# Transposed attention scores in three fp32r passes instead of one fp32 product, a new order in W2, and aggregated variances

## What was changed

The changed kernel takes the fp32 product of `kst` and `q` apart into three fp32r products that add into the same banks: `ksth` with `qr`, `kstl` with `qr`, and `ksth` with `ql`. `qr`, the rounded q, existed already for the row maxima; in steps with both `front` and `f` it is now written by one ScalarE instruction instead of two of VectorE. `ql = q - qr` and `kstl = kst - ksth` are new and made by GpSimd. In steps with both `f` and `front`, W2 runs as tile 0 hi, tile 2 hi, tile 0 lo, tile 1, tile 2 lo, tile 3, instead of tile after tile. The layer norms' mean and variance come from four `bn_aggr` and two small operations, instead of six small ones. `wk8` moves into a part of `e`.

```diff
@@ TensorE, scores_transposed
                 for g in range(4):
                     if t and g % 2 == 0:
                         pe.wait_ge(s_e, at(b, NJ * 4, j * 4 + g // 2 + 1))
-                    nc.tensor.matmul(ps[:, 2 + g, :], kst[quarter(g), :], q[quarter(g), t, :], start=True, stop=False)
+                    nc.tensor.matmul(ps[:, 2 + g, :], ksth[quarter(g), :], qr[quarter(g), t, :], start=True, stop=False)
+                for g in range(4):
+                    nc.tensor.matmul(ps[:, 2 + g, :], kstl[quarter(g), :], qr[quarter(g), t, :], start=False, stop=False)
+                pe.wait_ge(s_ql, at(b, NJ * KD, j * KD + t + 1))
+                for g in range(4):
+                    nc.tensor.matmul(ps[:, 2 + g, :], ksth[quarter(g), :], ql[quarter(g), t, :], start=False, stop=False)
@@ TensorE, step
-                if f and front:
-                    w2_tiles(*f, (0, 1, 2, 3))
-                elif f:
+                if f:
 
                     w2_product(*f, 0, "hi")
                     w2_product(*f, 2, "hi")
                     w2_product(*f, 0, "lo")
                     w2_tiles(*f, (1,))
                     w2_product(*f, 2, "lo")
+                if f and front:
+                    w2_tiles(*f, (3,))
@@ ScalarE
+            def q_round(b, j):
+                act.wait_ge(s_q, at(b, NJ * KD, (j + 1) * KD))
+                nc.scalar.activation(qr[:, :, :], q[:, :, :], ACT.Copy).then_inc(s_qr, 1)
...
                 if after and f:
                     layernorm1_apply(*after)
+                if front and f:
+                    q_round(*front)
                 if n:
                     pv_copy(*n)
@@ VectorE, variance
-                v.tensor_tensor(su, st[:, :, 0, :], st[:, :, 1, :], ALU.add)
-                v.tensor_tensor(dm, st[:, :, 0, 1], st[:, :, 1, 1], ALU.subtract).then_inc(s_halves, 1)
-                dve.wait_ge(s_halves, count)
-                v.tensor_scalar(mu, su[:, :, 1], 0.5 * sign, None, ALU.mult)
-                v.tensor_scalar(va, su[:, :, 2], 1.0 / D, EPS, ALU.mult, ALU.add)
-                v.scalar_tensor_tensor(out=vb, in0=dm, scalar=0.25, in1=dm, op0=ALU.mult, op1=ALU.mult).then_inc(s_parts, 1)
+                for k in tiles:
+                    a = v.bn_aggr(ln[1][:, k, :], ln[0][:, k].rearrange("p a c -> p (a c)"))
+                a.then_inc(s_parts, 1)
                 dve.wait_ge(s_parts, count)
-                v.tensor_tensor(ve, va, vb, ALU.add).then_inc(s_var, 1)
+                v.tensor_scalar(ln[3][:, t], ln[1][:, t, 0], sign, None, ALU.mult)
+                v.tensor_scalar(ln[6][:, t], ln[1][:, t, 1], EPS, None, ALU.add).then_inc(s_var, 1)
@@ VectorE, step
-                if front:
+                if front and not f:
                     q_round(*front)
@@ GpSimd, operands
-                g.tensor_tensor(kst[:, :].rearrange("p (h s) -> p h s", h=2), krep[:, bass.ds(b, 1), :].broadcast_to([P, 2, SK]),
-                                cst[:, C_D2:C_D2 + 2 * SK].rearrange("p (h s) -> p h s", h=2), ALU.mult).then_inc(s_km, 1)
+                for keys in (kst, ksth):
+                    g.tensor_tensor(keys[:, :].rearrange("p (h s) -> p h s", h=2), krep[:, bass.ds(b, 1), :].broadcast_to([P, 2, SK]),
+                                    cst[:, C_D2:C_D2 + 2 * SK].rearrange("p (h s) -> p h s", h=2), ALU.mult).then_inc(s_kr, 1)
+                pool.wait_ge(s_kr, 2 * (b + 1))
+                g.tensor_tensor(kstl[:, :], kst[:, :], ksth[:, :].bitcast(F32), ALU.subtract).then_inc(s_km, 1)
@@ GpSimd
+            def q_lo(b, j):
+                pool.wait_ge(s_qr, at(b, NJ, j + 1))
+                for c in range(KD):
+                    g.tensor_tensor(ql[:, c, :], q[:, c, :], qr[:, c, :].bitcast(F32), ALU.subtract).then_inc(s_ql, 1)
@@ GpSimd, step
                 if after:
                     rstd1(*after)
+                if front and not f:
+                    q_lo(*front)
...
                 if n:
                     rstd2(*n)
+                if front and f:
+
+                    pool.wait_ge(s_nm, at(front[0], NJ, front[1] + 1))
+                    q_lo(*front)
                 if not front and f:
                     last_x1_beta()
                 if f:
                     rstd(ln3, s_ln3v, s_ln3r, at(f[0], NJ, f[1] + 1))
```

More of the change, by code:

```diff
@@ L116, in layer_program @@
         wk = sb("wk", [P, KD, DK])
-        wk8 = sb("wk8", [P, KD, P])
         wv = sb("wv", [P, KD, DK])
@@ L133, in layer_program @@
         kmx = sb("kmx", [P, 4 * SK], F32R)
-        kst = sb("kst", [P, 2 * SK])
+        kst, ksth, kstl = sb("kst", [P, 2 * SK]), sb("ksth", [P, 2 * SK], F32R), sb("kstl", [P, 2 * SK], F32R)
         vd = sb("vd", [P, 2 * DK])
         def ln_buffers(n):
-            return (sb(f"st{n}", [P, NT, 2, 3]), sb(f"su{n}", [P, NT, 3]), sb(f"dm{n}", [P, NT]), sb(f"mu{n}", [P, NT]),
+            return (sb(f"st{n}", [P, NT, 2, 3]), sb(f"su{n}", [P, NT, 2]), sb(f"dm{n}", [P, NT]), sb(f"mu{n}", [P, NT]),
                     sb(f"va{n}", [P, NT]), sb(f"vb{n}", [P, NT]), sb(f"ve{n}", [P, NT]), sb(f"rs{n}", [P, NT]))
@@ L151, in layer_program @@
         q = sb("q", [P, KD, CH])
-        qr = sb("qr", [P, KD, CH], F32R)
+        qr, ql = sb("qr", [P, KD, CH], F32R), sb("ql", [P, KD, CH], F32R)
         mx = sb("mx", [P, NT, H])
@@ L159, in layer_program @@
         ctxT = e[:, 2:4, :].rearrange("p c (b a s) -> p c b a s", b=B, a=2)
+        wk8 = e[:, 4, 0:KD * P].rearrange("p (k n) -> p k n", k=KD)
         rD = sb("rD", [P, P])
@@ L216, in layer_program @@
         s_km = sem("score_operands_built")
-        s_ln1s, s_ln1h, s_ln1p = sem("ln1_stats"), sem("ln1_halves"), sem("ln1_var_parts")
+        s_ln1s, s_ln1p = sem("ln1_stats"), sem("ln1_mean_and_var")
         s_ln1v, s_ln1r, s_ln1b, s_ln1 = sem("ln1_var"), sem("ln1_rstd"), sem("ln1_bias"), sem("ln1_done")
-        s_ln2s, s_ln2h, s_ln2p = sem("ln2_stats"), sem("ln2_halves"), sem("ln2_var_parts")
+        s_ln2s, s_ln2p = sem("ln2_stats"), sem("ln2_mean_and_var")
         s_ln2v, s_ln2r, s_ln2b, s_ln2 = sem("ln2_var"), sem("ln2_rstd"), sem("ln2_bias"), sem("ln2_done")
-        s_ln3s, s_ln3h, s_ln3p = sem("ln3_stats"), sem("ln3_halves"), sem("ln3_var_parts")
+        s_ln3s, s_ln3p = sem("ln3_stats"), sem("ln3_mean_and_var")
         s_ln3v, s_ln3r, s_ln3 = sem("ln3_var"), sem("ln3_rstd"), sem("ln3_done")
@@ L226, in layer_program @@
         s_xTp, s_xTh, s_xTl = sem("xT_in_psum"), sem("xT_hi"), sem("xT_lo")
-        s_qp, s_q, s_qr = sem("q_in_psum"), sem("q_copied"), sem("q_rounded")
+        s_qp, s_q, s_qr, s_ql = sem("q_in_psum"), sem("q_copied"), sem("q_rounded"), sem("q_remainder")
+        s_kr = sem("keys_rounded_and_whole")
         s_sn, s_mx = sem("scores_for_max"), sem("max_taken")
@@ L1143, in variance @@
                 t = slice(tiles[0], tiles[-1] + 1)
-                st = ln[0][:, t]
-                su, dm, mu, va, vb, ve = [buffer[:, t] for buffer in ln[1:7]]
-                s_stats, s_halves, s_parts, s_var = sems
+                s_stats, s_parts, s_var = sems
                 dve.wait_ge(s_stats, stats_count)
-                v.tensor_tensor(su, st[:, :, 0, :], st[:, :, 1, :], ALU.add)
-                v.tensor_tensor(dm, st[:, :, 0, 1], st[:, :, 1, 1], ALU.subtract).then_inc(s_halves, 1)
-                dve.wait_ge(s_halves, count)
-                v.tensor_scalar(mu, su[:, :, 1], 0.5 * sign, None, ALU.mult)
-                v.tensor_scalar(va, su[:, :, 2], 1.0 / D, EPS, ALU.mult, ALU.add)
-                v.scalar_tensor_tensor(out=vb, in0=dm, scalar=0.25, in1=dm, op0=ALU.mult, op1=ALU.mult).then_inc(s_parts, 1)
+                for k in tiles:
+                    a = v.bn_aggr(ln[1][:, k, :], ln[0][:, k].rearrange("p a c -> p (a c)"))
+                a.then_inc(s_parts, 1)
                 dve.wait_ge(s_parts, count)
-                v.tensor_tensor(ve, va, vb, ALU.add).then_inc(s_var, 1)
+                v.tensor_scalar(ln[3][:, t], ln[1][:, t, 0], sign, None, ALU.mult)
+                v.tensor_scalar(ln[6][:, t], ln[1][:, t, 1], EPS, None, ALU.add).then_inc(s_var, 1)
             def stats(src, ln, sems, count, sign=1.0):
@@ L1169, in layernorm1_stats @@
                 dve.wait_ge(s_x[j], at(b, 16, 16))
-                stats(lambda k: xin[:, j, k, :], ln1, (s_ln1s, s_ln1h, s_ln1p, s_ln1v), c, -1.0)
+                stats(lambda k: xin[:, j, k, :], ln1, (s_ln1s, s_ln1p, s_ln1v), c, -1.0)
                 dve.wait_ge(s_m[j], at(b, 16, 16))
@@ L1232, in x1_stats @@
                 if half:
-                    variance(ln2, (s_ln2s, s_ln2h, s_ln2p, s_ln2v), c, 2 * c, -1.0)
+                    variance(ln2, (s_ln2s, s_ln2p, s_ln2v), c, 2 * c, -1.0)
             def mix(b, j, last, sems):
@@ L1340, in residual_stats @@
                 if half:
-                    variance(ln3, (s_ln3s, s_ln3h, s_ln3p, s_ln3v), c, 2 * c)
+                    variance(ln3, (s_ln3s, s_ln3p, s_ln3v), c, 2 * c)
             def tail_variance(i, stats, sign=1.0):
```

## What the kernel has to compute

```python
def attention(query, key, value, mask, Wq, bq, Wk, bk, Wv, bv, Wo, bo):   # query = layernorm(x)
    q, k, v = query @ Wq + bq, key @ Wk + bk, value @ Wv + bv       # q: 256 wide; k, v: 16 wide, shared
    q = q.reshape(b, s, 16, 16).transpose(0, 2, 1, 3)
    scores = einsum('bhqd,bkd->bhqk', q, k) / sqrt(16)
    scores = where(mask == 0, -1e9, scores)
    o = einsum('bhqk,bkd->bhqd', softmax(scores), v)
    return o.transpose(0, 2, 1, 3).reshape(b, s, 256) @ Wo + bo

def ffn(x, mix_kernel, W1, b1, W2, b2, Wo1, bo1, Wo2, bo2, gamma, beta):  # x = layernorm(x after attention)
    xm = mix_kernel[0] * x[s - 1] + mix_kernel[1] * x[s] + mix_kernel[2] * x[s + 1]
    h = einsum('bsd,pdm->bspm', xm, W1) + b1                        # 9 paths of 64
    paths = einsum('bspm,pmd->bspd', h, W2) + b2
    idx = argmax(tanh(xm @ Wo1 + bo1) @ Wo2 + bo2)                  # one path for each position
    return layernorm(x + paths[idx], gamma, beta)

x = x + attention(layernorm(x), ctx, ctx, mask, ...)
x = x + ffn(layernorm(x), ...)
```

## The kernel as it stood

| | before |
|---|---|
| median of three timed runs | 339.88 us (339.84 to 340.29) |
| the profiled execution's own time | 341.15 us |
| its span | 339.3 us |
| granted TensorE clock, mean | 0.986 of full speed |
| TensorE (PE) busy | 306.1 us, 90% |
| VectorE (DVE) busy | 269.8 us, 80% |
| GpSimd (POOL) busy | 194.1 us, 57% |
| ScalarE (ACT) busy | 178.8 us, 53% |

### Its profile

How to read it: one execution, slowest core, us unless ns; L and a number is a source line. 1 busy time by engine, 2 the same in 40 slices (tenths; PEclk the granted TensorE clock), 3 DMA queues, 4 the chain that set the end, 5 groups by cost and what they waited for, 6 DMA issues and landing times. The chain is left out here.

```text
span 339.3 us, 7009 instructions
## 1 busy us (share of the span) xinstructions
PE 306.1 (90%) x2700; PEld 224.0 (66%) x2700; DVE 269.8 (80%) x620; ACT 178.8 (53%) x279; POOL 194.1 (57%) x235
## 2 busy tenths in 40 slices
PE   1688978779899999999999999999999999899991
PEld 1563355365578766795778766795779578766891
DVE  2786698898769797989789797979598868495876
ACT  1354715814861686537842777357462655356620
POOL 0264001493196289925895299827884597519554
PEclk9999699999999999999999999999999999999998
DMA  7942200002002001200120010000100010001003
GB/s 218 231 103 68 77 2 1 2 1 79 3 6 74 2 2 62 77 3 0 65 65 16 0 63 2 2 0 3 64 2 1 0 65 2 0 2 43 22 0 124
DMA packets 20586, 13.14 MB, mean 39 GB/s; under 512 B 10113, under 2 KB 20426, under 8 KB 20554
## 3 DMA queue, kind: packets, MB, share of 16 engines
q1 hardware_dynamic: 18914, 12.14, 11.9%
q10 hardware_dynamic: 1640, 0.57, 0.7%
HBM read 8.51 MB, written 4.19 MB: 37 GB/s over the span
## 5 line engine op out<-in xcount | busy, mean ns | idle before, releaser
L1507 POOL TENSOR_TENSOR rs<-ve,halfneg 128x4 f32<-128x4 f32 x22 | 25.1, 1142 | 80.7 <-DVE ve L1155 80.7
L894 ACT ACTIVATE e<-ps 128x1024 f32<-128x1024 f32 x32 | 31.1, 1023 | 17.6 <-PE ps L577 17.6
L1192 DVE TENSOR_REDUCE mx<-ps 128x16 f32<-128x1024 f32 x32 | 38.0, 1214 | 0.3 <-PE ps L545 0.3
L1595 POOL TENSOR_TENSOR hml<-hs,hmh 128x512 fp32r<-128x512 f32 x28 | 35.0, 1277 | 5.3 <-ACT hmh L956 5.3
L700 PE MATMUL ps<-w2h,hmh 128*128 128x256 f32 (+1 forms) x140 | 35.6, 289 | 0.0
L701 PE MATMUL ps<-w2l,hmh 128*128 128x256 f32 (+1 forms) x140 | 34.6, 283 | 0.0
L946 ACT ACTIVATE hs<-ps,b1s 128x512 f32<-128x512 f32 x28 | 19.3, 689 | 23.4 <-PE ps L452 23.4
L613 PE MATMUL ps<-wo,osb 128*128 128x256 f32 x128 | 31.4, 391 | 0.0
L1312 DVE TENSOR_TENSOR hs<-hs,ps 128x512 f32<-128x512 f32 x28 | 18.5, 681 | 15.7 <-PE ps L680 15.7
L919 ACT ACTIVATE xh<-x,vb,rs 128x256 f32<-128x256 f32 x24 | 12.5, 590 | 33.0 <-POOL vb L1520 33.0
L1560 POOL TENSOR_TENSOR y<-xh2f,gms 128x256 f32<-128x256 f32 x24 | 20.4, 878 | 15.9 <-DVE xh2f L1164 15.9
(11 more groups left out here) (169 smaller groups left out, 772.5 us busy)
## 6 DMA issues: line engine op xcount, KB each, us to landing
xin<-in_x SPq DMA_DIRECT2D x8, 512.0 KB, 3.8
out<-y SPq DMA_DIRECT2D x6, 512.0 KB, 2.8
min_<-in_mask_Bx1xSxS_ik SPq DMA_DIRECT2D x8, 128.0 KB, 4.0
hs<-in_L_ffn_W SPq DMA_DIRECT2D x2, 288.0 KB
hs<-in_L_ffn_W SPq DMA_DIRECT2D x1, 512.0 KB
out<-y SPq DMA_DIRECT2D x2, 256.0 KB, 2.1
out<-xin SPq DMA_DIRECT2D x2, 256.0 KB, 2.3
cst<-in_constants SPq DMA_DIRECT2D x1, 384.0 KB, 6.6
```

The source lines that it names most:

```text
L894: nc.scalar.activation(e[:, 2 * i:2 * i + 2, :], ps[:, bank:bank + 2, :], ACT.Exp).then_inc(s_e, 1)
L1192: v.tensor_reduce(mx[:, k, :].rearrange("p (a h) -> p a h", a=2), ps[:, bank:bank + 2, :].rearrange("p a (h s) -> p a h s", s=SK), AX.X, A ...
L1507: g.tensor_tensor(ln[7][:, :], ln[6][:, :], halfneg[:, :], ALU.pow).then_inc(s_r, 1)
L1595: g.tensor_tensor(L.lo(m, r), L.selected(m, r), L.hi(m, r).bitcast(F32), ALU.subtract).then_inc(L.s_hl, 1)
```

## Timing with the edit

The kernel needs nearly the same time, 0.41% less.

The changed kernel takes 338.45 us (median; 336.57 to 340.90), the kernel before 339.34 us beside it (338.62 to 341.46). The ratio is 0.9959, with a 95% interval of 0.9939 to 0.9978: about 1.4 us faster by the ratio, although the two medians lie only 0.9 us apart. That is inside the forecast range, at half or less of the 3 us that were forecast. On another chip the ratio was 0.9945 (0.9920 to 0.9969).

A forecast was written before the change was run, and what follows sets the result against it. TensorE was taken to bound the kernel; cheaper scores at 16 sites save 1.8 to 4.3 us, 3 us expected, and all other terms are about zero. Forecast: 336.9 us, between 334.3 and 340.0.

The forecast's parts named there:

- the relief of VectorE: Full steps: rounding q on ScalarE takes near 1 us off VectorE, which mostly waits for TensorE there; no gain counted.
- Three passes are cheaper than one fp32 product: Transposed scores on TensorE: 0.8 to 0.96 us a site instead of 1.07, saving 1.8 to 4.3 us over 16.
- took something off because in the first steps TensorE would wait for exponentials instead: First three steps, without feed-forward work: part of the scores' saving turns into waits for exponentials, so 3 us expected.
- TensorE bounds the full steps, so its saving is the kernel's saving: Full steps: TensorE busy 35.67 of 36 us, VectorE 31.32, so only a score site's cost on TensorE counts.
- Moving the rounding and aggregating the variances is worth about zero: Rounding on ScalarE delays a copy that has slack; variance operations cost about the same either way, worth about zero.
- The new W2 order: W2 products on TensorE: the order removes no wait that TensorE has today; worth about zero.
- The remainders cost nothing: GpSimd, idle from 185.85 to 191.06: two subtractions of about 1.3 us fit before the scores at 191.17; no cost.
- The strongest way to a slower kernel: Transposed scores: weight loads don't hide, about 0.4 us a pass, 1.2 us replace 1.07, kernel 342 us; slower 0.13.

## Looking back

### Why the prediction was right or wrong

The main cause of the 0.4% is a sum of two parts of opposite sign. The cheaper score products and the relief of VectorE together shorten the kernel behind the first steps (from the third chunk's transposed scores to the end) by 4.56 us (262.57 to 258.01). GpSimd's new remainder of q, which in the first steps (up to those scores) runs beside VectorE's inversion of the softmax denominators or pushes other GpSimd work there, gives a good part of it back: TensorE waits longer, and more often runs at a lower clock. Without that remainder in the first steps, and although six score sites went back to fp32, the kernel took 336.21 us, a ratio of 0.9919 (0.9893 to 0.9945) instead of 0.9959 (0.9939 to 0.9978).

That the time fell inside the forecast range is in part luck. The 3 us of gain were to come from the scores alone, and with the scores alone the kernel was slower than before. What brought the time into the range were two terms that the prediction had at zero, the relief of VectorE and the remainder, with opposite signs.

**Three passes are cheaper than one fp32 product: right.** The forecast was 0.8 to 0.96 us a site instead of 1.07; the trace has 0.90 (190.47 to 191.37). Over 16 sites that is 2.7 us of TensorE's time. It was taken from bf16 products of the same shape and from short fp32r products, both in the profile, and that reading holds. The forecast also took something off because in the first steps TensorE would wait for exponentials instead; these waits in front of the scores grew from 1.2 to 1.6 us.

**TensorE bounds the full steps, so its saving is the kernel's saving: this step failed.** In the full steps, those that also have feed-forward work, TensorE was busy for 35.67 of 36 us, but VectorE was only 1.06 us ahead of it at the one-hot rows `oh` of the path choice, and at the inverted denominators `rDs` not ahead at all. With the scores in three passes, the operands that they need and nothing else of the change, the full steps took 37.51, 37.14 and 37.52 us, against 37.31, 37.26 and 37.31 before, and the kernel was slower (341.26 us, ratio 1.0044, interval 1.0018 to 1.0069). In the first and the third of these steps TensorE waited 0.46 us for the one-hot rows, which in the first were 1.02 us in the making instead of 0.27, beside a GpSimd subtraction.

The change brought about that meeting itself. Every second full step builds the key operands of a batch, and GpSimd now makes two more of them, `ksth` and `kstl`, ahead of the subtraction (the row of `kstl` is the remainder of the keys). With the scores alone:

```profile
129.68 0.90 POOL L1507 TENSOR_TENSOR ksth<-krep,cst 128x128 fp32r<-128x128 f32 x1
130.67 0.79 POOL L1510 TENSOR_TENSOR kstl<-kst,ksth 128x128 fp32r<-128x128 f32 x1
```

Counted from the step's first score product, the subtraction starts at 13.41 us before, and at 14.50 with the scores alone and 14.30 in the changed kernel, which have the two more. `oh` starts at 14.47, 14.81 and 13.32 us. So the new key operands moved the subtraction onto `oh`, and the relief of VectorE moved `oh` out of its way. The second of the three steps builds no keys, and there `oh` took 0.20 us.

**Moving the rounding and aggregating the variances is worth about zero: wrong.** All of the change but the scores gave a ratio of 0.9948 (0.9926 to 0.9970) by itself. Together with the scores it gives more than the sum: behind the first steps, the scores alone save 1.20 us (the part takes 261.37 instead of 262.57), the rest alone 1.91 us (260.66), both 4.56 us. In a full step before, the rounding took 0.76 us of VectorE just ahead of the operations that choose each position's path and end in `oh`. The variances looked even because they were read where nothing disturbs them. In the first half of the step, where GpSimd works at the same time, two of the six small operations take 0.59 and 0.69 us instead of 0.15 to 0.17:

```profile
121.26 0.59 DVE L1151 TENSOR_SCALAR mu<-su 128x4 f32<-128x4 f32 x1
...
121.84 0.69 DVE L1153 SCALAR_TENSOR_TENSOR vb<-dm 128x4 f32<-128x4 f32 x1
...
129.23 0.76 DVE L1186 CAST qr<-q 128x512 fp32r<-128x512 f32 x2
```

The aggregated form brings VectorE 0.82 us ahead there. No run had the rounding or the variances alone, so their shares stay open. The new W2 order shows next to nothing, as forecast: from the last products of row maxima to the transposes behind W2 it is 7.80 us before and 7.74 after. No run put it back alone either.

**The remainders cost nothing: right for the remainder of q in the full steps, wrong for that of the keys and in the first steps.** In a full step the remainder of q is done 2.4 us before the scores. The prediction looked at that place alone; what the key operands do to the full steps is told above. In the steps without feed-forward work the change calls it at another place, and there it runs beside the chain that TensorE waits for. The timeline after the change:

```profile
64.77 2.50 POOL L1537 TENSOR_TENSOR ql<-q,qr 128x512 fp32r<-128x512 f32 x2
64.81 0.96 DVE L1214 RECIPROCAL rD<-ps 128x128 f32<-128x128 f32 x1 [0.47 <-PE ps L602]
...
66.16 1.25 DVE L1219 SCALAR_TENSOR_TENSOR rDs<-rDs,cst,rD 128x128 fp32r<-128x128 f32 x1
...
67.47 0.39 PE L543 MATMUL ps<-cst,mT 64*128 64x512 bf16 x2 [2.17 <-DVE rDs L1219]
```

The kernel with no remainder there:

```profile
64.06 0.96 DVE L1221 RECIPROCAL rD<-ps 128x128 f32<-128x128 f32 x1 [0.47 <-PE ps L609]
...
65.32 0.35 DVE L1226 SCALAR_TENSOR_TENSOR rDs<-rDs,cst,rD 128x128 fp32r<-128x128 f32 x1
...
65.72 0.39 PE L543 MATMUL ps<-cst,mT 64*128 64x512 bf16 x2 [1.18 <-DVE rDs L1226]
```

The reciprocal takes 0.96 us in both, but the operation behind it, which reads two arrays from SBUF, takes 1.25 us beside the remainder and 0.35 us without. It ends at 67.41, just behind the remainder (67.27). The Trainium skill ("SBUF — State Buffer", section "Who interferes with whom") says that a VectorE instruction with two SBUF inputs contends with a GpSimd instruction that reads SBUF, that the one that came first keeps the port until it is done, and that an instruction with at most one such input, outside certain fast modes, does not contend. The trace agrees in all three: 1.25 against 0.35 us for two inputs, an end just after GpSimd's, and 0.96 against 0.96 us for the reciprocal, whose one input is in PSUM.

In the step before that, the remainder does its harm at one remove. It is done by 41.78 us, before the operation on two arrays starts, but it has pushed back GpSimd's sums of x and the output bias, and these run beside the inversion:

```profile
39.28 2.50 POOL L1537 TENSOR_TENSOR ql<-q,qr 128x512 fp32r<-128x512 f32 x2 [5.87 <-DVE qr L1195]
41.75 2.85 POOL L1544 TENSOR_TENSOR x<-xin,bos 128x256 f32<-128x256 f32 x4
```

The operation takes 0.72 us there (from 41.90) and TensorE waits 1.67 us. Without the remainder GpSimd has nothing to do from 36 to 50 us, the operation takes 0.35 us and TensorE waits 1.17.

**The clock was not in the sum.** In the changed kernel's profile TensorE idles 2.17 us at 65 us, the granted clock then is 0.66 from 68 to 78 us, and the output projection of that step takes 5.73 us where it took 3.72 at full clock before. The row after the change, and the one before it:

```profile
70.70 5.73 PE L620 MATMUL ps<-wo,osb 128*128 128x256 f32 x16
```

```profile
70.13 3.72 PE L613 MATMUL ps<-wo,osb 128*128 128x256 f32 x16
```

Over the executions whose clock was recorded, the mean clock was 0.977 or less in 32 of 56 with the remainder beside the inversion (the changed kernel twice, the fp32 products in the first batch, the scores alone) and in 1 of 66 without (the kernel before, everything but the scores, the remainder later or left out there). The remainder at that place makes a low clock much more frequent, but is neither enough for it nor the only way to it: the profile of everything but the scores, whose waits were as before, has 0.84 in two stretches.

How the loss divides between the longer wait and the clock no kernel shows by itself, as none had the one without the other. The trace shows 1.5 us more of waiting for `rDs` in two steps (2.35 to 3.84 us). The executions of the changed kernel say more. Sorted by mean clock they part without overlap: the 11 at 0.981 or more took 336.57 to 337.51 us (median 337.00), the 21 at 0.977 or less 337.58 to 340.90 us (median 339.09). So about 2 us went with the low clock in the executions that had it, and the median of the others is 0.8 us above the 336.21 us without the remainder. This is a sorting of executions, not an experiment on the clock.

**The strongest way to a slower kernel did not come.** It rested on passes of 0.4 us; they begin 0.23 to 0.34 us apart. The scores alone did come out slower, at 341.26 us, close to the 342 us of that case, but because of VectorE and GpSimd and not because of the passes.

### What to carry to other kernels

A busy share of 99% says that an engine is the bound today, not how far behind it the next one is: before a saving is summed up over the steps, read how long before its use each operand from the next engine is ready, and take at least as much out of that engine as is saved on the first. When work goes to an idle GpSimd, look at each place at which it is called, the first steps too, and ask which VectorE operation runs beside it and who waits for that: here the ones with two inputs from SBUF took up to 1.25 us instead of 0.35, and the rounding copy of the same size up to 0.79 instead of 0.23. Look also at what the added work pushes back on GpSimd. Undo the parts of a compound change one by one: here one part alone was slower, the other alone was as good as the whole, and both together gave more per step than their sum.

### What the runs showed of the hardware that was not expected

- Three passes of four fp32r products (32 rows, 512 columns, four row groups) start 0.33 and 0.23 us apart (190.47, 190.80, 191.03), and the next group starts 0.34 us behind the last of them. That is 0.30 us a pass, against 0.32 us for the bf16 group of the same shape.
- A small VectorE operation can cost six times its time because of where it falls: `oh` took 0.20, 0.27, 1.02 and 1.22 us in the same step of four kernels, by how much of a GpSimd subtraction of 1.27 us was still to run when it started (none begun, 0.21, 0.96 and about 1.2 us).
- The same kernel ran with a mean clock of 0.965 to 0.992 from one execution to the next, and its time followed: 336.57 to 337.51 us in the 11 executions at 0.981 or more, 337.58 to 340.90 us in the 21 at 0.977 or less.
- Idle stretches of TensorE of 1.7 to 2.2 us in two early steps came with mean clocks of 0.80 to 0.83 over 14 us and 0.66 over 10 us in two profiles of the changed kernel. Without the remainder there the idle stretches were 1.2 us and the clock full; but everything but the scores, also with 1.2 us, had 0.84 in both.
